# The last products of a shared expert, placed around the start of the attention scores

### Which function is being tuned?

```python
xn = layernorm(x)
q, k, v = ...                     # latent projections, rotated halves appended
scores = einsum('bhqd,bhkd->bhqk', q, k) / sqrt(HD)
attn = softmax(scores) @ v        # then @ Wo.T + bo
routed = ...                      # one of 8 experts for each token
shared = silu(xn @ shared_gate_w) * (xn @ shared_up_w) @ shared_down_w
return x + attn_out + shared + routed
```

### Which lines change?

The up product of unit 6 (matmuls 28 and 29) is made ahead of step 0, and ACT copies it out before its first score exponential. The up product of unit 7 (matmuls 30 and 31) is split: one matmul in step 0, the other in step 1, each between score tiles 1 and 2. Its copy stands after the third exponential of step 1. Unit 7 gets a gate and an up buffer in the words of the cosine table, which is free once the rotation is done; so ACT waits for unit 6 alone ahead of step 2, and SP waits for all eight units before expert weights are loaded over the table.

```diff
+        last_gate, last_up = cos_t[:, 0:HALF], cos_t[:, HALF:T]
...
                     sp.wait_ge(rot_ready, 4)
+                    sp.wait_ge(hid_ready, 8)
                     for e in range(E // 2):
                         load_expert(e, exp_low_in)
...
             for u in (6, 7):
                 act.wait_ge(gu_psum, u + 7)
-                act.wait_ge(hid_ready, u - 1)
-                nc.scalar.activation(sh_gate[u % 2], ps[:, u - 6, :], ACT.Silu).then_inc(gu_read, 1)
+                if u == 6:
+                    act.wait_ge(hid_ready, u - 1)
+                else:
+                    act.wait_ge(rot_ready, 4)
+                nc.scalar.activation(last_gate if u == 7 else sh_gate[u % 2], ps[:, u - 6, :], ACT.Silu).then_inc(gu_read, 1)
 
             def late_up(u):
                 act.wait_ge(gu_psum, u + 9)
-                nc.scalar.copy(sh_up[u % 2], ps[:, 6, :]).then_inc(gu_read, 1)
+                nc.scalar.copy(last_up if u == 7 else sh_up[u % 2], ps[:, 6, :]).then_inc(gu_read, 1)
 
             def exps(m, kt):
                 step = NT * m + kt
                 if step == 2:
-                    act.wait_ge(hid_ready, 8)
+                    act.wait_ge(hid_ready, 7)
...
-                    if j == 0 and step == 1:
-                        late_up(6)
-                    if j == GH - 1 and step == 1:
+                    if j == 2 and step == 1:
                         late_up(7)
...
             nc.scalar.activation(esc[:, :], top, ACT.Exp, scale=-1.0).then_inc(esc_ready, 1)
+            late_up(6)
             act.wait_ge(rot_ready, 4)
...
             def shared_unit(u):
                 fc, c = u % 4, u // 4
                 pool.wait_ge(gu_read, 2 * u + 2 if u < 6 else u + 9)
-                nc.gpsimd.tensor_tensor(hid[:, fc, c * HALF:(c + 1) * HALF], sh_gate[u % 2], sh_up[u % 2], ALU.mult)\
+                gate, up = (last_gate, last_up) if u == 7 else (sh_gate[u % 2], sh_up[u % 2])
+                nc.gpsimd.tensor_tensor(hid[:, fc, c * HALF:(c + 1) * HALF], gate, up, ALU.mult)\
                     .then_inc(hid_ready, 1)
...
             sgu_product(27)
             max_pair(24)
+            sgu_product(28)
+            sgu_product(29)
...
                     if step < 2:
-                        sgu_product(28 + 2 * step)
+                        sgu_product(30 + step)
                     elif was_kt > 0:
                         weigh(was_m, was_kt, LEFT, False)
...
-                    if step < 2:
-                        sgu_product(29 + 2 * step)
-                    elif was_kt > 0:
+                    if step >= 2 and was_kt > 0:
                         weigh(was_m, was_kt, RIGHT)
```

### What does the profiler show before the change?

One profiled execution on the slowest core, in us unless ns is written; L12 is line 12 of the kernel. 1 busy time (PEld: TensorE's weight loads), 2 busy tenths in 40 slices (PEclk: granted clock), 3 DMA queues, 4 the chain that ended last, 5 costly groups with the idle time before them and its releaser, 6 DMA issues.

```text
span 337.2 us, 6108 instructions
## 1 busy us (share of the span) xinstructions
PE 324.1 (96%) x2016; PEld 178.9 (53%) x2017; DVE 250.0 (74%) x311; ACT 216.6 (64%) x359; POOL 146.8 (44%) x144
## 2 busy tenths in 40 slices
PE   6999999988999999999999999999997999999995
PEld 2564465533333333343333332226885888888884
DVE  6445589988999999999999997376872657667123
ACT  1285212356888888988889889996663675766200
POOL 6206974515875040150703004344958634535063
PEclk9799999999999999999999999999998999999999
DMA  7834817249290395400022000845011111110035
GB/s 209 286 102 153 161 27 238 74 175 175 41 256 34 130 420 212 181 3 1 2 75 116 3 1 3 302 183 156 31 47 33 47 47 62 47 47 31 32 104 162
DMA packets 19590, 37.14 MB, mean 110 GB/s; under 512 B 4420, under 2 KB 11972, under 8 KB 18404
## 3 DMA queue, kind: packets, MB, share of 16 engines
q1 hardware_dynamic: 15312, 30.03, 28.2%
q0 software_dynamic: 1264, 4.06, 3.9%
q10 hardware_dynamic: 2992, 2.75, 2.7%
HBM read 26.39 MB, written 10.22 MB: 109 GB/s over the span
## 4 chain that ended last, share of the span: by engine, by line
PE 78%; DVE 8%; issue 5%; POOL 3%; DMA 2%; ACT 1%; ACTq 1%; POOLq 1%; DVEq 0%
PE ps L1238 20%; PE ps L1230 20%; PE ps L1072 7%; PE ps L1355 6%; PE ps L1135 5%; DVE negmax L658 4%; PE ps L1340 4%; PE ps L1342 3%; PE ps L1337 3%; POOL work L1034 2%; PE ps L1349 1%; PE ps L1114 1%; PE ps L1051 1%; DMA work<-sorted_y,dest_i 1%; PE ps L1299 1%
## 5 line engine op out<-in xcount | busy, mean ns | idle before, releaser
L658 DVE TENSOR_REDUCE negmax<-ps 128x1 f32<-128x1024 f32 x128 | 152.9, 1220 | 20.0 <-PE ps L1135 19.6
L1135 PE MATMUL ps<-stacks 48*128 48x512 f32 x256 | 85.5, 445 | 2.3 <-DVE negmax L658 2.2
L1230 PE MATMUL ps<-stacks 50*128 50x512 f32 x256 | 84.8, 449 | 0.4 <-ACT probs L528 0.4
L534 ACT ACTIVATE probs<-ps 128x512 f32<-128x512 f32 x136 | 73.4, 599 | 13.1 <-PE ps L1230 9.7
L1230 PEld LDWEIGHTS ps<-stacks 50*128 50x128 f32 x256 | 35.8, 184 | 57.2 <-ACT probs L534 26.9
L1238 PE MATMUL ps<-probs,v_ones 128*32 128x256 f32 (+1 forms) x568 | 51.8, 436 | 0.0
L1009 POOL TENSOR_TENSOR staged<-arena,staged 128x1024 fp32r<-128x1024 f32 x15 | 36.6, 2438 | 32.2 <-ACT staged L562 32.2
L1135 PEld LDWEIGHTS ps<-stacks 48*128 48x128 f32 x256 | 35.3, 185 | 14.2 <-DVE negmax L658 9.8
L534 ACT ACTIVATE resid<-ps 128x512 f32<-128x512 f32 x68 | 36.9, 599 | 7.5 <-PE ps L1230 6.6
L562 ACT CAST staged<-arena 128x1024 fp32r x30 | 31.2, 1044 | 13.8 <-PE ps L1342 13.7
L1072 PE MATMUL ps<-work 128*128 128x512 f32 x64 | 33.4, 640 | 1.0 <-ACT probs L516 0.9
(11 more groups left out here) (148 smaller groups left out, 416.2 us busy)
## 6 DMA issues: line engine op xcount, KB each, us to landing
arena<-gate_up SPq DMA_DIRECT2D x8, 1024.0 KB, 6.7
arena<-down SPq DMA_DIRECT2D x8, 512.0 KB, 7.9
parts_k<-parts SPq DMA_DIRECT2D x8, 256.0 KB
parts_q<-parts SPq DMA_DIRECT2D x8, 256.0 KB
sorted_x<-den POOLq DMA_DIRECT2D x1, 1920.0 KB, 8.4
tile_x<-sorted_x SPq DMA_DIRECT2D x15, 128.0 KB, 2.0
sorted_y<-probs ACTq DMA_DIRECT2D x15, 128.0 KB, 1.7
stacks<-parts_k SPq DMA_DIRECT2D x6, 256.0 KB, 4.4
```

Source lines behind the costliest of these rows:

```text
L534: nc.scalar.activation(probs_of[step % 3][:, j, :], ps[:, ring_bank(e), :], ACT.Exp, scale=HD ** -0.5).then_inc(ring_read, 1)
L658: nc.vector.tensor_reduce(negmax[:, c, side, 4 * jj + qt:4 * jj + qt + 1], ps[:, 2 + 2 * (i % 2):4 + 2 * (i % 2), :], AX.XY, ALU.max, nega ...
L1135: last = pe.matmul(ps[:, 2 + 2 * (n % 2) + kh, :], q_stack[rows, g, c, jj, qt * P:(qt + 1) * P], k_stack[rows, g, jj, kh * HALF:(kh + 1) * ...
L1230: pe.matmul(ps[:, ring_bank(e), :], k_stack[rows, g, j % SLOTS, kt * P:(kt + 1) * P], q_stack[rows, g, c, j % SLOTS, :], start=True, stop= ...
```

### How fast was the old version?

| | |
|---|---|
| median of three runs | 338.13 us (337.80 to 339.47) |
| the profiled execution's own time | 338.99 us |
| its span in the profile | 337.2 us |
| PE busy | 324.1 us, 96% |
| DVE busy | 250.0 us, 74% |
| ACT busy | 216.6 us, 64% |
| POOL busy | 146.8 us, 44% |
| granted PE clock, mean of the span | 0.989 of full speed |

### What did the forecast say?

The prediction took DVE's row-maximum reductions, 2.44 us per step, as the bound, so only removed DVE idle time counts. Block 28 starting earlier wins 0.6 us: 338.13 - 0.6 = 337.5 us, between 336.3 and 338.6 us.

### Faster or slower?

Run time went up by 0.91%.

| | before | after |
|---|---|---|
| median, same session, 13 executions each | 338.44 us (337.80 to 344.41) | 342.60 us (339.37 to 353.83) |
| ratio, 95% interval | | 1.0091 (1.0054 to 1.0129) |
| profiled execution, its span | 338.99 us, 337.2 us | 343.80 us, 342.0 us |
| mean granted PE clock of that span | 0.989 | 0.968 |

The change made the kernel slower.

A forecast was written before the change was run, and what follows sets the result against it.

The forecast's parts named there:

- gain of 0.6 us: Block 28 no longer waits for PE, starting near 74.8 instead of 75.42 us; routing arithmetic and blocks 29 and 30 follow.
- From there DVE runs without gaps and carries 0.6 us to the end of the maxima: After DVE's 0.91 us idle ahead of block 31, no further idle time; 0.6 us saved reaches the end of the maxima.
- PE can't run ahead of DVE: In the score steps, PE makes two maximum blocks per step and waits for DVE to free the banks.
- the strongest way to slower: Products ahead of step 0, 1.25 us, delay first scores and ACT's exponentials, so the time ends at 338.8 us.
- the ring of banks: Three banks that could hold PE and DVE back through steps 0 and 1 by half of 1.25 us.
- The pair ahead of step 0: Shared matmuls put before step 0, priced at 1.25 us, said to nearly eat the first gain.
- block 26 comes about 0.1 us late: DVE's row-maximum block 26 was to start about 0.1 us late, with block 27 at about 73.6 us as before.
- DVE sets the pace of the steps: Where the change acts, two row-maximum reductions of 1.22 us, 2.44 us per step, set the pace.
- ACT's wait of 1.4 us on POOL: ACT's wait on the last product of POOL, 1.4 us, disappears but buys nothing more.
- 0.91 us of idle time stay ahead of block 31: In step 2 block 31 stands behind DVE's block 29 and the undivided weighing, so DVE's 0.91 us idle stays.

### Why was the prediction wrong?

The prediction was 337.5 us, a gain of 0.6 us, in a range of 336.3 to 338.6. Measured were 342.60 us against 338.44, a ratio of 1.0091 (1.0054 to 1.0129): slower by over 0.5%, to which it had given a chance of 0.07.

**The main cause.** The change brings PE, the matrix engine, to the middle of step 2 about 1.2 us earlier (its third score tile starts at 78.63 instead of 79.87 us): steps 0 and 1 hold one shared matmul of 1.25 us each instead of two, and a wait of 0.93 us for one of ACT's copies is gone. But the thing PE must wait for in step 2, DVE's reduction of row-maximum block 29, ends when it always did (PE goes on at 80.91 instead of 80.97 us). PE stands still for 1.78 us instead of 0.71, and then the granted clock falls from 1.00 to 0.50, from about 81 to 94 us in the profiled execution. In those 13 us PE makes 67 matmuls instead of 111 and DVE is busy 7.94 us instead of 11.97. DVE's idle time ahead of the maxima grows by 4.8 us in all, the span by 4.8 us. With eight useless matmuls (and the wait for their bank) in the gap of the changed kernel, and nothing else altered, it took 339.37 us, 1.000 (0.997 to 1.003) of the kernel before, and none of its 11 executions had a mean clock below 0.989. In the kernel before, without the change, DVE held up by 1.9 us made PE stand still 2.60 us, the clock fell to 0.50, and the median of four executions was 342.89 us. These two runs from opposite sides show the cause. The Trainium skill, "TensorE: Matmul & The Clock Gate", section "What's actually happening", says that PE's clock is gated to 1.2 GHz or let through at 2.4 GHz by how busy the engine has been of late; by that rule, the trace agrees, with 1.00 up to the gap and 0.50 after it.

How often it happens matters as much as how long it lasts. A mean clock of 0.989 is what the profiled execution of the kernel before has without any drop in step 2: its clock was low for a short while in the first 40 us (0.96 on average) and again between 245 and 280 us (0.94 and 0.96). A mean below 0.985 says that there was more than that, though not where. All executions, by their mean clock:

| kernel | PE idle in step 2, profiled execution | below 0.985 | below 0.98 | median |
|---|---|---|---|---|
| before (two later sessions) | 0.71 us | 7 of 38 | 3 of 38 | 338.49 and 338.26 us |
| after | 1.78 us | 11 of 13 | 9 of 13 | 342.60 us |
| after, gap filled | 0.2 us | 0 of 11 | 0 of 11 | 339.37 us |
| after, gap half filled | 0.81 us | 3 of 10 | 2 of 10 | 338.45 us |
| new order alone | 1.8 us | 3 of 4 | 3 of 4 | 349.14 us |
| new buffers alone | 0.71 us | 2 of 10 | 0 of 10 | 338.73 us |
| before, DVE 0.15 us late | 0.90 us | 1 of 10 | 1 of 10 | 339.50 us |
| before, DVE 1.9 us late | 2.60 us | 4 of 4 | 2 of 4 | 342.89 us |

The two executions of the change that kept a clock of 0.989 and 0.987 took 339.37 and 339.65 us; those of the kernel before at 0.989 took 339.15 to 339.87. So where the clock holds, the change is neither a gain nor a loss, as far as two executions show it.

**The step that failed.** "From there DVE runs without gaps and carries 0.6 us to the end of the maxima." It took PE's speed as given, and so put the longer wait of PE at nothing. The same prediction had seen that PE can't run ahead of DVE; it did not ask what a longer wait does to PE afterwards. In its place the runs showed a stand of 1.78 us, half the clock for 13 us behind it, and 4.8 us more of DVE's idle time. Nor did DVE run without gaps before the change: it stood 0.82 us ahead of the reductions at 103.62 us. The range, and the strongest way to slower (a loss of 0.7 us in the ring of banks), were both drawn up at a whole clock.

**The gain of 0.6 us was mis-sized as well.** The prediction had block 28 start 0.6 us earlier and everything behind it follow. What came of it up to block 29 was 0.06 us (79.68 instead of 79.74 us).

- The row with two matmuls in 1.25 us was read as a pair, the two halves of one product. But each unit's product is two matmul calls, and the trace records each of these 32 calls twice (64 records), so that row is one call, half a product. The pair ahead of step 0 is four records and takes 2.11 us, not 1.25, and the first score tile comes at 71.76 instead of 69.68 us. The prediction's "block 26 comes about 0.1 us late" was really 0.6 us of idle time ahead of it; block 27 starts at 74.48 instead of 73.57, and block 28 ends 0.2 us late (76.84 against 76.64) instead of 0.6 us early.
- Of this 0.26 us came back in the routing arithmetic, which took 2.84 instead of 3.10 us. POOL's product of unit 6 no longer lay over its first operation, but the one of unit 7 lay over a later one.

**What was right.** That DVE sets the pace of the steps, and that an earlier score or exponential buys nothing by itself. That ACT's wait of 1.4 us on POOL is not on the path: with the new buffers alone, in the old order, the wait was gone and the ratio was 1.0012 (0.998 to 1.0045). That 0.91 us of idle time stay ahead of block 31: with PE's gap filled by eight useless matmuls they are 0.91 us again.

**What stays open.** Why the drop lasts until 94 us in one execution and about 116 in another, and why the same stand is followed by it in some executions and not in others. Nor do the runs tell whether it is this one stand that counts or PE's idle time of the whole stretch: PE also waited 0.22, 0.21 and 0.48 us for ACT shortly before it, and the filling raised PE's busy time between 69 and 81 us from 9.31 to 11.08 us (9.51 before the change). Only the profiled executions show where the clock fell; for the others there is the mean alone. Nor was it tried whether another piece of useful work in the gap would make the earlier order pay.

### What carries over to other kernels?

When a change lets PE arrive earlier at a wait whose end does not move, the price is not zero: look at how long PE now stands still, and at the granted clock of the stretch behind it, before calling idle time free. If the earlier arrival is wanted for another reason, keep PE at work in the gap: eight useless matmuls there brought 342.60 us back to 339.37, against 338.49 for the kernel before in that session. And check the count of records against the calls in the code before pricing a row: one float32 matmul can stand there as two.

### What did the runs show of the hardware?

- The clock falls after short gaps, and not every time. It went to 0.50 behind 1.78 us of standing still in the changed kernel, and in one execution with half the gap filled behind 0.81 us, while it stayed at 1.00 behind 0.71 us in the profiled execution of the kernel before and behind 0.90 us with DVE 0.15 us late. In the changed kernel it stayed low for 13 us or more although PE was busy all that time (13.00 of 13.00 us).
- The same stand can go either way. Late in the kernel PE stands still for 2.30 to 2.33 us, waiting for POOL, in each of the eight profiled executions. In six of them the clock fell to 0.50 behind it, for about 3.4 us; in two (the gap of step 2 filled, and half filled) it stayed at 1.00. In the kernel before (the gap, then the low clock; each line has the window and its length in us, the busy time of PE, PE's weight loads, DVE, ACT and POOL, then the granted clock, the DMA share and GB/s):

```profile
255.00:257.00 2.00, 0.00 (x0) 0.00 (x0) 0.00 (x0) 0.58 (x1) 2.00 (x1) 1.00 0.19 66
259.00:261.00 2.00, 2.00 (x7) 1.44 (x6) 0.00 (x0) 0.61 (x1) 1.21 (x1) 0.50 0.00 0
```

- The moment of the drop varies. In the changed kernel it came at 81.0 us, just as PE went on (80.91 us), and the weighing took 1.94 us. With the new order alone and with DVE held up 1.9 us it came only some 1.7 us after PE had gone on, and the weighing still took 1.06 and 1.07 us. In the late stand of the changed kernel it came at 261.9 us, before PE went on at 262.22.
- Small operations of DVE can stand behind one of POOL. Before the change a 128x64 tensor-tensor took 1.15 us and ended within 0.1 us of POOL's 1.27 us product; after it the same operation took 0.21 us, and a 128x15 tensor-scalar under POOL's next product 0.85 us instead of 0.17 (two lines of the kernel before, then three of the changed one):

```profile
76.36 1.27 POOL L880 TENSOR_TENSOR hid<-probs 128x512 f32<-128x512 f32 x1 [6.65 <-ACT probs L516]
76.56 1.15 DVE L756 TENSOR_TENSOR arena<-arena,cst 128x64 f32<-128x64 f32 x1
78.15 1.27 POOL L885 TENSOR_TENSOR hid<-arena 128x512 f32<-128x512 f32 x1 [4.29 <-ACT arena L521]
78.29 0.28 DVE L766 TENSOR_REDUCE arena<-arena 128x15 f32<-128x120 f32 x1
78.60 0.85 DVE L767 TENSOR_SCALAR tile_exp_i<-arena 128x15 int32<-128x15 f32 x1
```

The reduction between them ran at its usual 0.28 us. The Trainium skill, "SBUF — State Buffer", section "SBUF: two separate sides", describes a port pair that DVE and GpSimd (POOL) share as a lock: whichever starts first holds it for its whole instruction, and the other waits. On DVE's side it names operations in a 2-port mode and, against a GpSimd operation that reads SBUF, those with two SBUF inputs. By that rule, the trace agrees for the tensor-tensor (1.15 us), which has two such inputs, and for the reduction, which has one and took 0.28 us. The tensor-scalar has one input too, so its 0.85 us fit only if it ran in a 2-port mode, which the trace doesn't show.
